# Keys and values of a second attention made ahead of it and kept in DRAM

**Trace summary.** The page is one execution under the profiler, slowest core; times in us unless marked ns, Lnnn a source line. Parts: engine busy times, 40 slices in busy tenths (PEclk is TensorE's granted clock), DMA queues, the critical chain, the costliest instruction groups (busy, mean ns, idle before and its releaser), DMA issues. The chain is left out here.

```text
span 1440.9 us, 24665 instructions
## 1 busy us (share of the span) xinstructions
PE 1220.8 (85%) x7204; PEld 891.8 (62%) x7204; DVE 873.8 (61%) x2516; ACT 582.3 (40%) x1106; POOL 445.7 (31%) x587
## 2 busy tenths in 40 slices
PE   1398899999876889868959869489999889999997
PEld 1295677777665677656747657366666555555554
DVE  7998989999822576545635557355565425353534
ACT  2125566555531226546633346145555431212110
POOL 2248345454454046721237155321120000000000
PEclk9999999999997999989979969689999899999999
DMA  9000000000001725959266536510010000000000
GB/s 279 6 2 2 1 1 1 1 1 1 1 1 23 233 86 149 314 182 318 75 196 183 156 90 127 154 15 9 9 16 1 2 1 0 15 0 15 0 15 15
DMA packets 90117, 97.07 MB, mean 67 GB/s; under 512 B 20040, under 2 KB 74826, under 8 KB 89996
## 3 DMA queue, kind: packets, MB, share of 16 engines
q1 hardware_dynamic: 77708, 70.32, 15.8%
q0 software_dynamic: 12288, 25.26, 6.6%
HBM read 76.59 MB, written 18.96 MB: 66 GB/s over the span
## 5 line engine op out<-in xcount | busy, mean ns | idle before, releaser
L3348 ACT ACTIVATE m_silu<-m_psG 128x512 f32<-128x512 f32 x48 | 28.7, 597 | 215.3 <-PE m_psU L3468 215.3
L3401 DVE TENSOR_TENSOR m_act<-m_silu,m_psU 128x512 f32<-128x512 f32 x48 | 33.0, 688 | 122.4 <-ACT m_silu L3348 107.7
L2170 PE MATMUL gq_psH<-gq_xT,gq_w 128*128 (+1 forms) x564 | 98.6, 300 | 5.4 <-ACT gq_w L1895 2.7
L2170 PEld LDWEIGHTS gq_psH<-gq_xT,gq_w 128*128 128x128 f32 x564 | 78.9, 201 | 30.4 <-issue 25.9
L3468 PE MATMUL m_psG<-m_xnT,m_gate 128*128 128x512 f32 x192 | 92.0, 602 | 2.1 <-PEq L193 2.1
L2180 PE MATMUL gq_psY<-leaf_w,gq_hT 128*128 (+1 forms) x282 | 89.8, 401 | 3.5 <-DVE gq_hT L2056 3.1
L3468 PE MATMUL m_psU<-m_xnT,m_up 128*128 128x512 f32 x192 | 90.7, 595 | 0.0
L2056 DVE SCALAR_TENSOR_TENSOR gq_hT<-gq_xT,unit_leaf,gq_act 128x128 f32<-128x128 f32 x141 | 49.6, 352 | 45.4 <-ACT gq_act L1903 29.5
L766 DVE MATCH_REPLACE8 s_product_a_rest<-a_top,s_product_a_rest 128x256 f32<-128x256 f32 x192 | 76.1, 408 | 0.3 <-issue 0.3
L206 POOL TENSOR_SCALAR m_rstd<-m_mean_var 128x4 f32<-128x4 f32 x4 | 0.9, 232 | 240.1 <-DVE m_mean_var L1298 240.1
L2762 ACT ACTIVATE c_probT<-c_psA 128x2048 f32<-128x2048 f32 x32 | 60.1, 1877 | 32.3 <-PE c_psA L3056 32.3
(11 more groups left out here) (532 smaller groups left out, 3066.6 us busy)
## 6 DMA issues: line engine op xcount, KB each, us to landing
leaf_w<-in_group_w SPq DMA_DIRECT2D x128, 128.0 KB, 4.1
leaf_w<-in_group_w SPq DMA_DIRECT2D x64, 256.0 KB, 5.3
gq_x<-sorted_x_v SPq DMA_DIRECT2D x16, 130.0 KB, 4.0
gq_x<-sorted_x_k SPq DMA_DIRECT2D x16, 129.5 KB, 4.4
gq_x<-sorted_x_q SPq DMA_DIRECT2D x16, 129.0 KB, 2.7
rows_f<-token_rows SPq DMA_DIRECT2D x8, 257.0 KB, 3.4
a_w<-in_L_xattn_W SPq DMA_DIRECT2D x2, 1024.0 KB, 12.9
sorted_y_q<-gq_y SPq DMA_DIRECT2D x16, 128.0 KB, 7.2
```

The lines of the kernel that those rows point to most:

```text
L2170: last = pe.matmul(psH[n % 2][:, 0:P], w1[n % 3][:, c, :], xT[:, c, bass.ds(g * -P + u * P, P)], start=(c == 0), stop=(c == DC - 1))
```

**Old kernel.**

| what | before |
|---|---|
| time, median of 3 runs (lowest to highest) | 1448.45 us (1446.64 to 1450.58) |
| profiled execution: time, span | 1442.97 us, 1440.9 us |
| TensorE (PE) busy, share of the span | 1220.8 us, 85% |
| VectorE (DVE), ScalarE (ACT) busy | 873.8 us, 582.3 us |
| mean granted TensorE clock | 0.942 |
| token attention: first DMA issue, first TensorE product | 739.06 us, 745.62 us |
| f's product: first TensorE product, first product of gathered rows | 827.45 us, 840.57 us |
| second attention: first key product, first query product | 906.02 us, 924.49 us |
| first product of the experts | 1167.57 us |
| PE busy in 988.00:1014.00, clock | 25.67 of 26.00 us, 1.00 |
| one reduction of scores to maxima (DVE, line 2865), mean | 1226 ns |
| one exponential over 128x2048 (ACT, line 2762), mean | 1877 ns |

**Reference program.**

```python
def _L1_xattn_ref(x, y, wq, bq, wk, bk, wv, bv, wo, bo):
    N_HEADS = 16
    DIM_HEAD = 16
    q = (x @ wq + bq).reshape(B, Sq, H, D).transpose(0, 2, 1, 3)
    k = (y @ wk + bk).reshape(B, -1, H, D).transpose(0, 2, 1, 3)
    v = (y @ wv + bv).reshape(B, -1, H, D).transpose(0, 2, 1, 3)
    scores = jnp.einsum('bhqd,bhkd->bhqk', q, k) / jnp.sqrt(jnp.asarray(D, x.dtype))
    attn = jax.nn.softmax(scores, axis=-1)
    out = jnp.einsum('bhqk,bhkd->bhqd', attn, v)
    out = out.transpose(0, 2, 1, 3).reshape(B, Sq, E)
    return out @ wo + bo
...
x = x + _L0_xattn_ref(_layernorm(x), ctx_768, ...)   # first attention (a state space kernel and FiLM)
x = x + _L0_ffn_ref(_layernorm(x), ...)              # leaf products q, k, v; a token attention; leaf product f
x = x + _L1_xattn_ref(_layernorm(x), ctx_768, ...)   # the second attention
x = x + _L1_ffn_ref(_layernorm(x), ...)              # mixture of experts
```

**Change tried.** Keys and values of all eight batches are made before the second attention and stored to two DRAM tensors. The keys are made at the head of the token attention, in eight units of two products of 512 columns, with 16 instead of 32 rows to a head; ScalarE packs the weights for that and copies the results. The values are made at the head of f's product, four products of 256 columns to a batch. The biases enter the products as a row of ones in the context. The second attention fetches the keys and values of each batch by DMA and has no key or value product and no bias addition left; the rows of -1 that take up the maxima are written once into the key buffers.

```diff
+        self.keys = nc.dram_tensor("second_keys", (D, B * S), F32, kind="Internal").ap()
+        self.values = nc.dram_tensor("second_values", (B * S, 32 * H1), F32, kind="Internal").ap()
+        self.keys_out = [self.lasting_sem(f"second_keys_out{n}") for n in range(4)]
+        self.values_out = [self.lasting_sem(f"second_values_out{n}") for n in range(2)]
...
+        values = None
+        if beside:
+            values = ValuesAhead(core, own, beside.value_weights, psH + psY[1:3])
...
                 else:
+                    values.set_sums(pool)
                     gather()
...
                 if not route:
+                    values.store(sp)
                     for t in range(NT):
...
+                else:
+                    values.act(act)
...
                     pack(0)
+                    values.dve(dve)
                 found = [read_words(dve, 0)]
...
                     count(0)
                     rank(0)
+                    for b in range(4):
+                        values.pe(pe, b)
                     find_tokens()
+                    values.pe(pe, 4)
                     words_of(0)
+                    for b in range(5, B):
+                        values.pe(pe, b)
                 found = [read_words(pe, 0)]
...
+class KeysAhead:
+    UNITS = 2 * B // 2
+    def __init__(self, core, ctx, banks):
+        self.core, self.banks = core, banks
+        self.wk = core.sb(ctx, "ahead_wk", [CP, 2, 32 * H1])
+        self.packed = core.sb(ctx, "ahead_wk_packed", [CP + 1, 2, D])
+        self.out = [core.sb(ctx, f"ahead_keys{n}", [P, 2 * S]) for n in range(4)]
+        (self.loaded, self.ready, self.made, self.read) = (core.sem("keys_" + n) for n in (
+            "loaded", "ready", "made", "read"))
+    def load(self, sp):
+        dram = self.core.dram
+        sp.dma_start(self.wk[:], dram["c_wk"].rearrange("(c p) n -> p c n", p=CP)
+                     ).then_inc(self.loaded, 16)
+        with self.core.nc.allow_non_contiguous_dma(reason="one row of 256 biases"):
+            for c in range(QC):
+                sp.dma_start(self.packed[CP:CP + 1, 0, c * 4 * DH1:(c + 1) * 4 * DH1]
+                             .rearrange("a (r d) -> a r d", r=4),
+                             dram["c_bk"][:, c:c + 1].rearrange("(r x) a -> a r x", r=4)
+                             [:, :, 0:DH1]).then_inc(self.loaded, 16)
+    def store(self, sp):
+        for n in range(self.UNITS):
+            sp.wait_ge(self.read, n + 1)
+            sp.dma_start(self.core.keys[n % 2 * P:(n % 2 + 1) * P,
+                                        n // 2 * 2 * S:(n // 2 + 1) * 2 * S],
+                         self.out[n % 4][:]).then_inc(self.core.keys_out[n % 4], 16)
+    def ones(self, pool):
+        pool.memset(self.core.ctx_ones[CP:CP + 1, 0, :], 1.0).then_inc(self.ready, 1)
+    def act(self, act):
+        act.wait_ge(self.loaded, 16 * (1 + QC))
+        for c in range(2):
+            act.activation(self.packed[0:CP, c, :].rearrange("p (h d) -> p h d", d=DH1),
+                           self.wk[:, c, :].rearrange("p (h x) -> p h x", x=32)[:, :, 0:DH1],
+                           ACT.Copy).then_inc(self.ready, 1)
+        for n in range(self.UNITS):
+            act.wait_ge(self.made, n + 1)
+            if n >= 4:
+                act.wait_ge(self.core.keys_out[n % 4], 16 * (n // 4))
+            act.activation(self.out[n % 4][:], self.banks[n % 4][:], ACT.Copy
+                           ).then_inc(self.read, 1)
+    def pe(self, pe):
+        pe.wait_ge(self.loaded, 16 * (1 + QC))
+        pe.wait_ge(self.ready, 3)
+        for n in range(self.UNITS):
+            if n >= 4:
+                pe.wait_ge(self.read, n - 3)
+            for c, rows in enumerate((CP + 1, CP)):
+                last = pe.matmul(self.banks[n % 4][:],
+                                 self.packed[0:rows, c, n % 2 * P:(n % 2 + 1) * P],
+                                 self.core.ctx_ones[0:rows, c, n // 2 * 2 * S:
+                                                    (n // 2 + 1) * 2 * S],
+                                 start=(c == 0), stop=(c == 1))
+            last.then_inc(self.made, 1)
+    def free(self, eng):
+        eng.wait_ge(self.read, self.UNITS)
+class ValueWeights:
+    def __init__(self, core, ctx):
+        self.wv = core.sb(ctx, "ahead_wv", [CP + 1, 2, D])
+        self.loaded = core.lasting_sem("ahead_wv_loaded")
+        self.dram = core.dram
+    def load(self, sp):
+        sp.dma_start(self.wv[0:CP], self.dram["L1_xattn_wv"].rearrange("(c p) n -> p c n", p=CP)
+                     ).then_inc(self.loaded, 16)
+        sp.dma_start(self.wv[CP:CP + 1, 0, :], row(self.dram["L1_xattn_bv"])
+                     ).then_inc(self.loaded, 16)
+class ValuesAhead:
+    BY_ACT = 5
+    def __init__(self, core, ctx, weights, banks):
+        self.core, self.weights, self.banks = core, weights, banks
+        self.out = [core.sb(ctx, f"ahead_values{n}", [P, ST, 32 * H1]) for n in range(2)]
+        (self.blank, self.made, self.act_read, self.dve_read) = (core.sem("values_" + n) for n in (
+            "blank", "made", "act_read", "dve_read"))
+    def store(self, sp):
+        for b in range(B):
+            self.wait_read(sp, b)
+            sp.dma_start(self.core.values[b * S:(b + 1) * S, :]
+                         .rearrange("(t p) n -> p t n", p=P),
+                         self.out[b % 2][:]).then_inc(self.core.values_out[b % 2], 16)
+    def heads(self, n):
+        return self.out[n].rearrange("p t (h x) -> p t h x", x=32)
+    def set_sums(self, pool):
+        for n in range(2):
+            pool.memset(self.out[n][:], 0.0).then_inc(self.blank, 1)
+        for n in range(2):
+            pool.wait_ge(self.blank, n + 1)
+            pool.memset(self.heads(n)[:, :, :, DH1:DH1 + 1], 1.0).then_inc(self.blank, 1)
+    def wait_read(self, eng, b):
+        if b < self.BY_ACT:
+            eng.wait_ge(self.act_read, b + 1)
+        else:
+            eng.wait_ge(self.dve_read, b + 1 - self.BY_ACT)
+    def wait_made(self, eng, b):
+        eng.wait_ge(self.made, b + 1)
+        eng.wait_ge(self.blank, 4)
+        if b >= 2:
+            eng.wait_ge(self.core.values_out[b % 2], 16 * (b // 2))
+    def parts(self, b):
+        return (self.heads(b % 2)[:, :, :, 0:DH1],
+                self.banks[b % 4][:].rearrange("p (t h d) -> p t h d", t=ST, h=H1))
+    def act(self, act):
+        for b in range(self.BY_ACT):
+            self.wait_made(act, b)
+            act.activation(*self.parts(b), ACT.Copy).then_inc(self.act_read, 1)
+    def dve(self, dve):
+        for b in range(self.BY_ACT, B):
+            self.wait_made(dve, b)
+            dve.tensor_copy(*self.parts(b)).then_inc(self.dve_read, 1)
+    def pe(self, pe, b):
+        if b == 0:
+            pe.wait_ge(self.weights.loaded, 16 * 2)
+        if b >= 4:
+            self.wait_read(pe, b - 4)
+        for t in range(ST):
+            at = b * S + t * P
+            for c, rows in enumerate((CP + 1, CP)):
+                last = pe.matmul(self.banks[b % 4][:, t * D:(t + 1) * D],
+                                 self.core.ctx_ones[0:rows, c, at:at + P],
+                                 self.weights.wv[0:rows, c, :], start=(c == 0), stop=(c == 1))
+        last.then_inc(self.made, 1)
...
+        keys = KeysAhead(core, own, [b[:].rearrange("p a s -> p (a s)") for b in (
+            psF, psL, psY, psO)])
...
+                keys.load(sp)
                 sp.dma_start(nw[:], dram["L0_ffn_f_nwT"].rearrange("(c p) n -> p c n", p=P)
                              ).then_inc(loaded, 16)
                 nbs = dram["L0_ffn_f_nb"].rearrange("(n a) -> n a", a=1)
                 sp.dma_start(nb[:, 0:1], nbs[0:P]).then_inc(loaded, 16)
                 sp.dma_start(nb[0:MASKED, 1:2], nbs[P:NN]).then_inc(loaded, 16)
+                value_weights.load(sp)
+                keys.store(sp)
                 for b in range(B):
                     for pair in range(2 * b, 2 * b + 2):
                         weights.load_pair(sp, 3, pair)
...
+                keys.act(act)
                 for k in range(B + 3):
...
+                keys.pe(pe)
                 for k in range(B + 3):
                     a, b, c, d = k, k - 1, k - 2, k - 3
+                    if k == 1:
+                        keys.free(pe)
...
+        shift = sb("shift_rows", [P, 1])
...
         with nc.Block() as block:
             @block.sync
             def _(sp):
+                def keys(b):
+                    if b >= QK_SLOTS:
+                        reached(sp, keyed, b - QK_SLOTS)
+                    else:
+                        sp.wait_ge(blank, 2 + b)
+                    for r in range(4):
+                        sp.dma_start(
+                            kT[b % QK_SLOTS][32 * r:32 * r + DH1],
+                            core.keys[:, b * S:(b + 1) * S].rearrange("(c x) s -> x c s", c=QC)
+                            [r * DH1:(r + 1) * DH1]).then_inc(k_in[b % QK_SLOTS], 16)
```

(180 more changed lines are left out.)

**Predicted.** TensorE looked like the second attention's bound, with the score bank's alternating users limiting the gain. Terms +13 + 7 + 2 - 3 = +19 us, less a little for falls that do not come, gave 1464 us, range 1439 to 1486.

**Effect.** Change in run time: +1.4%.

| | before | after |
|---|---|---|
| time, median of 10 runs (lowest to highest) | 1445.03 us (1441.39 to 1450.58) | 1464.80 us (1461.79 to 1469.05) |
| span of the profiled execution | 1440.9 us | 1461.5 us |
| mean granted TensorE clock | 0.942 | 0.905 |

The change made the kernel slower: the ratio is 1.0137, with a 95% interval of 1.0121 to 1.0154, some 20 us. The median of before is now taken over ten runs; the 1448.45 us known when the forecast was made came from three.

The account below looks back on a forecast made before the run.

Parts of the forecast that it names:

- The chain through the score bank: Second attention: users of the one-buffer score bank alternate, so removing three key and value products gains only 1.2 us a batch.
- The price of the idle time: Second attention: two waits a batch drop TensorE's clock, about 1.7 us each; some 13 us more over six batches.
- The front of the token attention: Token attention's head: key products take 14.6 us, about 8 us are free, so the attention starts 7 us later.
- The values in f's product: f's product: making the values there costs about 2 us.
- The start of the second attention: Second attention's start: the first query product no longer waits for keys, a gain of some 3 us.
- falls that do not come: Second attention: some expected clock falls may not happen; the sum is taken less a little for them.
- The other side: Whole kernel: clock stays up, stage keeps its 9 us, front hides most key products; 1439 us; chance of faster 0.27.

**Why the prediction was right, and which of its terms were off.**

**Main cause.** The change emptied TensorE in a stage that TensorE bounded by only 1.2 us a batch, and the emptied engine lost its clock. Before, a batch of the second attention took 27.08 us with TensorE busy throughout at 2.4 GHz. With the key and value products gone TensorE waited about 1.5 us twice in a batch for the exponential; the granted clock fell to 1.2 GHz behind 12 of 13 such waits, and a batch took 30.74 us. When those idle times were filled with products that nobody reads, the clock stayed at 2.4 GHz, a batch took 25.91 us and the kernel 1435.99 instead of 1464.80 us. So the lost clock cost 28.8 us, more than the whole loss of some 20 us.

**The chain through the score bank, 1.2 us a batch: right.** Three products of 1.82 us were taken out of every batch, 5.5 us, and the forecast was that only 1.2 us of it would show, since scores, maxima, keyed product and exponential take turns on one buffer. With the clock kept up a batch took 25.91 instead of 27.08 us, 1.17 less. From keyed product to the next scores it is 3.22 us where a key product had made it 3.39; from scores to the keyed product 2.54 us instead of 3.39.

**The price of the idle time, 13 us net of the chain's gain: right in kind, too small.** Each fall was put at 1.7 us, two of them at 3.4 a batch. They cost 4.83 us a batch (30.74 less 25.91): a mean clock of 0.83 over 30.74 us is about 10.4 us at the lower level, some 5.2 us of work at full clock. The two are not alike. The one full batch without the first fall took 29.12 us, so that fall cost 1.6 us, as forecast, and lasted about 3 us. The other lasted about 7 us and cost 3.2: it is the term that was mis-sized. From first scores to the experts the stage became 21.5 us longer: 16.6 in five full batches (not six), 4.1 in the first batch, which was not counted (its clock stood at 0.50 for some 17 us where it had been 1.00), 2.3 from the last batch to the experts, and 1.5 less in the second.
The Trainium skill, "TensorE: Matmul & The Clock Gate", section "A second HAM failure mode: psum-queue depth-cycling", tells of a kernel whose short idles between groups of matmuls make the clock go back and forth between the two levels; by that rule the time rises, and the trace agrees, with falls to 0.50 behind 12 of the 13 waits of 1.49 or 1.50 us.

**The front of the token attention, 7 us: too small, 9.5 us.** The sum put the key products at 14.6 us, all at full clock, and took 8 of these as hidden, since TensorE had waited or run at the lower clock there. They took 17.2 us: the clock stood at about 0.50 for the first two of eight units, which took 3.54 and 3.32 us instead of 1.72. Of the 17.2 us all but 9.5 were hidden, 7.7, nearly the forecast 8; the mis-sized term is the length of the products, which had to run through the low clock themselves. TensorE's waits for ScalarE and VectorE in the attention's first batches (0.88, 1.48 and 0.88 us) also stayed; what they cost was not separated. With the keys made ahead in the kernel before and nothing else changed, the kernel took 9.7 us longer (95% interval 5.3 to 13.6), so the front's delay shows in the whole time. In the profiled execution it did so by a detour: by the second attention's first scores some 3 us had been taken up, and its first two batches took 3.9 us longer, with the clock at its lower level for longer.

**The values in f's product, 2 us: nearly free, 0.5 us.** The first product of gathered rows came 17.2 us after the stage's first product instead of 13.1, but the granted clock was 1.00 from there on, where it had been 0.74 in the comparable 19.5 us before. The work at the lower clock and the value products changed places. The forecast had given no working for its 2 us.

**The start of the second attention, -3 us: right for its reason, but -9.1 us in all.** The first query product used to wait for the keys, whose bias rows GpSimd had to prepare: 5.07 us lay between the first transposes of x and that product, and 1.84 after. That is the 3 us of the forecast. The rest the sum did not have. Nearly as much came from the gathers of x: from their issue to the statistics it was 9.6 us before, when the statistics waited for the gathers, and 6.7 after, when they came right behind VectorE's writing of the key buffers. After the change the experts' weights start to load only after the keys (at 925.58 instead of 905.99); that the shared DMA engines explain the shorter gathers is read from the order of the issues and was not tried by itself. The stage also began 3.1 instead of 5.3 us behind the end of f's product. It did the same with the keys made ahead in the kernel before, where the second attention is unchanged, so it does not hang on the change there; the cause stays open. The last 0.8 us lie between the first query product and the first scores (5.09 instead of 5.92 us).

That the forecast of 1464 us met the 1464.80 us so closely is luck. First, terms that were off cancelled: the falls and the front cost some 11 us more than forecast, the values and the start gave 7 to 8 us more, and the clock at the start of the experts, already up, gave another 1.7. Second, the sum of +19 us, less some 3 us for falls that do not come, leads to 1464 us from 1448.45 us, the median of three runs: a change of 15.5 us. Nearly all falls came and the change was 20 us, but in ten runs the kernel before stood at 1445.03 us, 3.4 lower.

**The other side.** The faster case was that the clock stays up and the front hides most of the key products, and 1439 us was its time. With the clock kept up by filler the kernel took 1435.99 us, so keeping the clock up was enough to turn slower into faster. That the two times are close is partly luck: the front still cost 9.5 us, and the start of the second attention gave 6 us that the faster case did not count.

**What to carry to other kernels.**

Before work is taken off a busy engine, see which chain is next: here 5.5 us of products hid a chain only 1.2 us shorter. Work taken off TensorE that leaves it waiting can cost more than it gave, as the clock falls with the idle time; where the last batch of a stage already lacks that work, its rows show in the trace of before what all batches will do. Work moved to a "free" front is longer than its price at full clock if the clock is still low there: 17.2 instead of 14.6 us here, of which 9.5 delayed what follows, and the whole kernel by about as much.

**What the runs showed of the hardware that was not expected.**

Useless products in idle gaps made a kernel 28.8 us faster, 2%. Of 13 idle times of 1.49 or 1.50 us before score products 12 were followed by a fall to the lower clock, and in the full batches a fall lasted about 3 or about 7 us although TensorE was busy nearly from its beginning to its end; with the idle time before a score product cut to 0.20 us no full batch showed a fall. A batch that ran at a mean clock of 0.83 showed TensorE as busy as before, 26.61 against 26.75 us, with 241 instead of 265 instructions: the busy time alone hides such a loss.
